# Gated addition by chunk in the last MLP layer, and an output stage of two-tile couples, in a transformer kernel on one core

**Profile.** How to read it: one execution, slowest core, us unless ns; L and a number is a source line. 1 busy time by engine, 2 the same in 40 slices (tenths; PEclk the granted TensorE clock), 3 DMA queues, 4 the chain that set the end, 5 groups by cost and what they waited for, 6 DMA issues and landing times.

```text
span 4617.4 us, 67601 instructions
## 1 busy us (share of the span) xinstructions
PE 4362.3 (94%) x25656; PEld 2583.8 (56%) x25656; DVE 3253.9 (70%) x4408; ACT 2180.8 (47%) x3539; POOL 2723.8 (59%) x1215
## 2 busy tenths in 40 slices
PE   7999999999999999999999999969999897999898
PEld 5455454454554544545545445447777675777665
DVE  5877778778777787787787877546666455666455
ACT  5445444444444444444444444435666344666442
POOL 2767667667676676676776767834454332454332
PEclk7999999999999999999999999989999998999999
DMA  2000000000000000000000000010000100000001
GB/s 77 8 11 7 14 11 5 11 15 7 11 13 8 11 5 11 15 7 11 13 8 11 6 16 5 2 60 1 1 1 1 38 1 19 1 1 1 0 1 37
DMA packets 81402, 55.75 MB, mean 12 GB/s; under 512 B 48532, under 2 KB 71016, under 8 KB 81128
## 3 DMA queue, kind: packets, MB, share of 16 engines
q1 hardware_dynamic: 81128, 51.92, 4.2%
HBM read 30.66 MB, written 4.19 MB: 8 GB/s over the span
## 4 chain that ended last, share of the span: by engine, by line
POOL 46%; PE 20%; issue 20%; ACT 6%; DVE 5%; POOLq 2%; DMA 1%; ACTq 0%; SPq 0%; DVEq 0%
POOL accp L760 42%; PE psum L1758 6%; POOL accp L756 3%; PE psum L1888 2%; PE psum L1804 2%; PE psum L1818 2%; ACT lp L1001 2%; PE psum L1901 2%; PE psum L1795 2%; POOL ug_l L817 1%; DVE hn_h L1421 1%; PE psum L1790 1%; DVE uf L1442 1%; POOLq L753 1%; ACT k_l L991 1%
## 5 line engine op out<-in xcount | busy, mean ns | idle before, releaser
L760 POOL TENSOR_TENSOR accp<-accp,prob 128x1024 f32<-128x1024 f32 x704 | 1767.5, 2511 | 492.4 <-ACT prob L925 413.9
L925 ACT ACTIVATE prob<-psum 128x1024 f32<-128x1024 f32 x1024 | 1020.2, 1024 | 1462.9 <-PE psum L1576 1384.2
L1188 DVE TENSOR_REDUCE mx<-psum 128x1 f32<-128x512 f32 x1984 | 1277.1, 685 | 346.6 <-PE psum L1543 297.7
L1588 PE MATMUL psum<-prob,vv 128*64 128x512 f32 x4096 | 992.3, 605 | 0.0
L1543 PE MATMUL psum<-kh,qh 64*128 64x512 f32 x2048 | 494.8, 473 | 56.7 <-DVE mx L1188 49.0
L1588 PEld LDWEIGHTS psum<-prob,vv 128*64 128x64 f32 x4096 | 248.6, 136 | 490.5 <-issue 424.1
L791 POOL TENSOR_TENSOR lp<-lp,lrcp 128x1024 f32<-128x1024 f32 x128 | 242.3, 1893 | 450.2 <-DVE lrcp L1348 450.2
L1543 PEld LDWEIGHTS psum<-kh,qh 64*128 64x128 f32 x2048 | 205.9, 185 | 523.6 <-DVE mx L1188 442.9
L1576 PE MATMUL psum<-nm,one 64*128 64x512 f32 x2048 | 428.9, 408 | 13.7 <-ACT prob L925 6.2
L1576 PE MATMUL psum<-qh,kh 64*128 64x512 f32 x2048 | 412.6, 391 | 0.0
L1576 PE MATMUL psum<-qh,kl 64*128 64x512 f32 x2048 | 412.2, 391 | 0.0
(11 more groups left out here) (217 smaller groups left out, 6812.8 us busy)
## 6 DMA issues: line engine op xcount, KB each, us to landing
kl<-kl SPq DMA_DIRECT2D x64, 256.0 KB, 3.8
wqk<-L_attn_Wq SPq DMA_DIRECT2D x64, 64.0 KB, 2.0
rot_l<-const_rot SPq DMA_DIRECT2D x2, 2048.0 KB, 8.7
out<-lpT SPq DMA_DIRECT2D x32, 128.0 KB, 1.7
wqkv_l<-L_ffn_wqkv SPq DMA_DIRECT2D x4, 768.0 KB, 9.9
w_l<-L_ffn_w SPq DMA_DIRECT2D x4, 618.0 KB
wqk<-L_attn_Wk SPq DMA_DIRECT2D x32, 64.0 KB, 2.0
wv_p<-L_attn_Wv SPq DMA_DIRECT2D x16, 128.0 KB, 2.2
```

The source lines that it names most:

```text
L760: pool.tensor_tensor(acc_p[cp][:], first[:], prob[kt % PRING][:], ALU.add).then_inc(pool_sum, 1)
L925: act.activation(prob[t % PRING][:], psum[:, S_BANK + 2 * (t % 2):S_BANK + 2 * (t % 2) + 2, :].rearrange("p a b -> p (a b)"), ACT.Exp, sca ...
L1188: dve.tensor_reduce(mx4[:, e, qt, c:c + 1], ps, AX_X, ALU.max).then_inc(ring_free, 1)
L1588: mm = pe.matmul(psum[j * DH:(j + 1) * DH, O_BANK, :], vv[:, kt, s * DH:(s + 1) * DH], prob[t % PRING][:, j * T:(j + 1) * T], start=(kt == ...
```

**Old kernel.**

| quantity | value |
|---|---|
| median of 3 runs | 4617.21 us |
| lowest and highest | 4609.65 and 4619.05 us |
| time of the profiled execution | 4619.22 us |
| its span | 4617.4 us |
| mean granted TensorE clock | 0.976 of full speed |
| busy: TensorE, VectorE, ScalarE, GpSimd | 94%, 70%, 47%, 59% of the span |
| output stores | 32 of 128 KB, 1.7 us median from issue to landing |

**Reference program.**

```python
h = _layernorm(x, axis=-1) * (1 + ca) + sa
x = x + ga * _L0_attn_ref(h, ...)              # 16 heads, full attention
h = _layernorm(x, axis=-1) * (1 + cb) + sb
x = x + gb * _L0_ffn_ref(h, ...)               # two layers

def _layer(x, ...):                            # one of the two layers of _L0_ffn_ref
    ...
    x = x + o @ wo                             # after local attention
    h = shift_token(x)
    h = (h - mu) / jnp.sqrt(var + 1e-05) * lg + lb
    h = h @ w1 + b1
    a, g = jnp.split(h, 2, axis=-1)
    h = a * jax.nn.gelu(g, approximate=False)
    x = x + h @ w2 + b2
    return x
```

**Modification.** In the last layer's MLP VectorE now does the gated addition for a chunk's 512 tokens, in both halves, right after that chunk's residual; a semaphore orders it behind the residual's own write. The four large operations after the last chunk are gone. The output stage works on couples of tiles: four transposes fill one PSUM bank of 512 columns, one copy takes all of it, and one store moves 256 KB. All eight banks and eight places for the copies are used. VectorE copies the couples with even numbers and ScalarE those with odd numbers.

```diff
-        ot_full, ot_tok = sem("ot_full"), sem("ot_tok")
-        stored = [sem(f"stored{i}") for i in range(4)]
+        ot_full, ot_tok = sem("ot_full"), [sem(f"ot_tok{i}") for i in range(2)]
+        stored = [sem(f"stored{i}") for i in range(8)]
...
-        tok_out = [lpT[:, i].rearrange("p s n -> p (s n)") for i in range(4)]
+        tok_out = [lpT[:, 2 * i:2 * i + 2].rearrange("p t s n -> p (t s n)") for i in range(4)]
+        tok_out += [lp[:, 2 * i:2 * i + 2, :].rearrange("p t n -> p (t n)") for i in range(4)]
+        OUT_COUPLES = B * KT // 2
+
+        def copy_out(eng, copy, k):
+
+            eng.wait_ge(ot_full, k + 1)
+            if k >= 8:
+                eng.wait_ge(stored[k % 8], 16 * (k // 8))
+            copy(tok_out[k % 8], psum[:, k % 8, :]).then_inc(ot_tok[k % 2], 1)
...
-            for t in range(B * KT):
-                sp.wait_ge(ot_tok, t + 1)
-                sp.dma_start(out[t // KT, t % KT * P:(t % KT + 1) * P, :], tok_out[t % 4]).then_inc(stored[t % 4], 16)
-            for i in range(4):
-                sp.wait_ge(stored[i], B * (4 * KT))
+            for k in range(OUT_COUPLES):
+                b, at = divmod(k, KT // 2)
+                sp.wait_ge(ot_tok[k % 2], k // 2 + 1)
+                sp.dma_start(out[b, 2 * at * P:2 * (at + 1) * P, :].rearrange("(t p) d -> p t d", p=P),
+                             tok_out[k % 8].rearrange("p (t d) -> p t d", d=D)).then_inc(stored[k % 8], 16)
+            for i in range(8):
+                sp.wait_ge(stored[i], 16 * (OUT_COUPLES // 8))
...
+            for k in range(1, OUT_COUPLES, 2):
+                copy_out(act, lambda dst, src: act.activation(dst, src, ACT.Copy), k)
             phase_end(act, PH_STORE)
...
                     op.then_inc(y_read, 1)
+                    if l == LAYERS - 1:
+                        dve.wait_ge(y_read, m + 2)
+                        b, at = divmod(c, CHUNKS)
+                        for h in range(HALVES):
+                            xs = xT[:, b, h, at * T:(at + 1) * T]
+                            op = dve.scalar_tensor_tensor(xs, xf[:, h, columns(b, at * T, T)], mod[:, 10 + h, b:b + 1], xs, ALU.mult, ALU.add)
+                        op.then_inc(fin_ok, 1)
...
-            for b in range(B):
-                for h in range(HALVES):
-                    op = dve.scalar_tensor_tensor(xT[:, b, h, :], xf[:, h, columns(b, 0, N)], mod[:, 10 + h, b:b + 1], xT[:, b, h, :], ALU.mult, ALU.add)
-                op.then_inc(fin_ok, 1)
-            for t in range(B * KT):
-                dve.wait_ge(ot_full, t + 1)
-                if t >= 4:
-                    dve.wait_ge(stored[t % 4], 16 * (t // 4))
-                dve.tensor_copy(tok_out[t % 4], psum[:, t % 4, 0:D]).then_inc(ot_tok, 1)
+            for k in range(0, OUT_COUPLES, 2):
+                copy_out(dve, dve.tensor_copy, k)
...
-            for t in range(B * KT):
-                b, at = divmod(t, KT)
-                if at == 0:
-                    pe.wait_ge(fin_ok, b + 1)
-                if t >= 4:
-                    pe.wait_ge(ot_tok, t - 3)
-                for h in range(HALVES):
-                    mm = pe.transpose(psum[:, t % 4, h * P:(h + 1) * P], xT[:, b, h, at * P:(at + 1) * P], identf[:])
+            for k in range(OUT_COUPLES):
+                b, at = divmod(k, KT // 2)
+                pe.wait_ge(fin_ok, k // 2 + 1)
+                if k >= 8:
+                    pe.wait_ge(ot_tok[k % 2], (k - 8) // 2 + 1)
+                for t in range(2):
+                    for h in range(HALVES):
+                        cols = slice((2 * at + t) * P, (2 * at + t + 1) * P)
+                        mm = pe.transpose(psum[:, k % 8, (t * HALVES + h) * P:(t * HALVES + h + 1) * P], xT[:, b, h, cols], identf[:])
                 mm.then_inc(ot_full, 1)
```

**Estimate beforehand.** The tail was taken to be bound by TensorE's 64 transposes, transfers nearly keeping pace: 4617.2 less 11 us of tail plus 2.7 us in the loop gives 4609, rounded down to 4608.5 us, range 4602 to 4616.

**Effect.** The edit hardly moved the run time (-0.24%).

The changed kernel took 4604.05 us (median of 11 runs, 4598.83 to 4611.76) against 4615.26 us for the kernel before in as many runs (4609.34 to 4621.96). The ratio is 0.9976, with a 95% interval of 0.9968 to 0.9984: 11.2 us, or 0.24%, faster. The range of 4602 to 4616 us holds the time. The saving by the medians lies just outside the outcome that had been given the highest chance, within 0.2%; the interval of 0.16% to 0.32% holds that bound.

The account below looks back on a forecast made before the run.

Parts of the forecast that it names:

- the outcome that had been given the highest chance: Whole kernel: time within 0.2% of the kernel before, chance 0.48, against 0.44 faster and 0.08 slower.
- Gating moved into the loop: Tail: one chunk's addition of about 1.5 us replaces 9.14 us after the last chunk; TensorE starts at about 4587.6.
- The output stage: Tail: eight full-bank slots end the copies' waits for old transfers; two engines share copies of about 0.7 us each.
- TensorE would set the pace: Tail: 64 transposes at 0.23 us spacing need about 15 us, ending near 4602.6; last copy and transfer follow, to 4606.4.
- what the prediction had put second: Tail: the whole output's packets took 12.8 us, so the transfers can nearly keep pace with the transposes.
- The loop's cost: MLP chunk boundaries: gating delays centring and square, exposing about 0.45 us at six boundaries, 2.7 us given back.
- A rival that one run could not refuse: MLP loop: more VectorE work or traffic costs wherever it stands, chunk periods staying at 28.27 us; no chance given.
- The way to a slower kernel: Loop and tail: 1.5 us exposed at seven boundaries, transfer-bound tail saves only 7 us; 4620.5 us, slower given 0.08.

**Why the prediction was right in kind and its sum too small.**

**The main cause.** The stretch from the last chunk's residual to the end fell from 33.04 to 19.65 us, 13.4 us, and the chunk loop grew by 2.9 us: 10.5 us net, where the measured medians say 11.2. Two causes share the 13.4 us about equally. VectorE's gated addition behind the last residual shrank from 9.14 us to 1.41, the rest having gone into the loop: with the gating by chunk alone the stretch was 26.51 us, 6.5 less. And copies no longer wait for old stores, so the transfers run without pause: with the new output stage alone the stretch was 25.67 us, 7.4 less. The gating paid for its gain with the loop's 2.9 us, so net it is worth 3.7 us and the output stage 7.4. Neither half hides the other.

**Gating moved into the loop: right.** The prediction had one pair of about 1.5 us behind the last residual for the four operations of 9.14 us, and TensorE's start some 3.2 us behind that residual. The pair took 1.41 us, and TensorE started 3.06 us behind it.

**The output stage: the mechanism right, the size off.** The forecast was that each copy of the old stage waited for an old transfer, and that none would any more. Of the old stage's 32 copies only 11 did wait, at least one in each round of four after the first. In the changed kernel none did: the engines' waits of the output stage name TensorE, where before they named stores. The waits, in us in total, times and the longest, first of the kernel before from 4595 to 4617:

```profile
PE psum L1936 <- DVE lpT L1466: 6.7, 8, 2.9
DVE lpT L1466 <- DMA out<-lpT: 5.5, 11, 2.6
```

and of the changed kernel from 4584.9 to 4601:

```profile
ACT lpT L1098 <- PE psum L1950: 9.8, 4, 8.1
...
DVE lpT L298 <- PE psum L1950: 2.7, 4, 1.3
```

That too few places held the old stage was then shown from both sides. With two places of 256 KB, and all else of the new stage kept, the stretch rose from 19.65 to 29.24 us; with the old stage and its four places of 128 KB made eight, it fell from 26.51 to 23.35. Enough places are a necessary condition and not the whole of the gain: of the 6.9 us between the old and the new stage, 3.2 come with more places alone, 2.0 of them because eight places outlast the old stage's slow first round of stores (3.7 to 3.9 us to landing instead of 1.7, for a reason that stays open). The other 3.7 come with couples, full banks, two copying engines and larger places together; their shares were not measured.

**The step that failed: TensorE would set the pace.** The sum took 15 us for the 64 transposes, then a copy of 0.7 and 3.1 us to the end, 18.8 us from TensorE's start. The transposes took 10.05 us, and from TensorE's start to the end passed 16.6 us. The spacing of 0.23 us had been read from eight transposes in 1.97 us without a look at the granted clock of that stretch. The table by stretch shows it (length in us; busy time and number of instructions that touch the stretch, for TensorE, its weight loads, VectorE, ScalarE and GpSimd; granted TensorE clock, DMA share, GB/s), for the kernel before:

```profile
4591.00:4595.50 4.50, 1.66 (x8) 1.26 (x6) 4.50 (x4) 0.00 (x0) 0.00 (x0) 0.50 0.00 0
...
4600.00:4606.00 6.00, 5.16 (x24) 3.06 (x22) 4.13 (x11) 0.00 (x0) 0.00 (x0) 0.74 0.67 220
4606.00:4612.00 6.00, 4.44 (x21) 2.01 (x20) 4.58 (x12) 0.00 (x0) 0.00 (x0) 1.00 0.72 236
```

and for the changed kernel:

```profile
4584.80:4590.00 5.20, 5.20 (x25) 5.20 (x26) 2.04 (x3) 1.19 (x2) 0.00 (x0) 0.50 0.46 150
4590.00:4591.00 1.00, 1.00 (x8) 1.00 (x7) 0.08 (x2) 0.60 (x1) 0.00 (x0) 0.65 0.91 293
4591.00:4595.00 4.00, 3.85 (x36) 3.61 (x34) 3.27 (x5) 2.50 (x5) 0.00 (x0) 1.00 1.01 331
4595.00:4601.00 6.00, 0.00 (x0) 0.00 (x0) 0.14 (x1) 0.48 (x1) 0.00 (x0) 0.71 0.91 302
```

The eight transposes of the estimate ran at a granted clock of 0.50 (1.2 GHz), after 6.37 us in which TensorE had nothing to do. In the changed kernel the first 25 do so too; then, with TensorE busy without a gap, the clock is 1.00 (2.4 GHz), and the transposes start 0.11 us apart instead of 0.21. The smaller part of the error is the 0.23 us itself: at 0.21 the 64 would have taken 13.6 us even at the low clock. So TensorE was done early, and the limit became what the prediction had put second: the transfers, at a share of 1.01 and 331 GB/s, 14.75 us from the first store's issue to the end for packets of 12.8 us. One more trace bears it out: with the gating behind the next chunk's second tile the 64 transposes took 8.84 us, 1.2 less, and the stretch to the end only 0.5 less (19.17 us). The 2.2 us between 18.8 and 16.6 is nearly all that the forecast saving lacked: 8.7 us were forecast and 11.2 measured. The forecast time was 4.4 us too long, because the kernel before also came out 1.9 us faster than the 4617.2 that the sum started from (4615.26).

**The loop's cost: right in size, with one boundary too few.** The prediction had 0.45 us at six boundaries, 2.7 us, and nothing for the last chunk. Measured were 0.34 us at six boundaries, 2.04 us, and 0.87 us in the last chunk, 2.9 in all. That the forecast 2.7 lies so close is partly luck: its one term was too large, and the other was missing. The chain was the forecast one: centring 1.45 us late, square 0.34 us late, TensorE's wait for the squares 0.59 us instead of 0.30. In the last chunk no squares are made, but TensorE comes to its third tile sooner, and the tile's PSUM bank is not free until VectorE has read the first one:

```profile
PE psum L1901 <- DVE uf L1455: 0.6, 1, 0.6
```

This line, of TensorE's waits of the changed kernel from 4559.5 to 4585, has no counterpart in the kernel before. It shows 0.6 of the 0.87 us. Put into VectorE's idle time ahead of the next residual, the same operations cost the loop nothing: 166.77 us for the six periods, as before, and 4600.98 us for the kernel.

**A rival that one run could not refuse.** Put behind the second tile of the next chunk, the gating still cost almost as much (168.46 us for six periods against 168.83 and, before, 166.79). That looked as if VectorE's work had a price anywhere. It was a second collision: the two operations lengthened each other on VectorE and GpSimd (2.43 us for 1.42, 1.56 for 1.28). The Trainium skill, in "SBUF — State Buffer", section "SBUF: two separate sides", describes a port pair of the on-chip memory that a VectorE instruction with two inputs there and a GpSimd instruction that reads there hold in turns, each for its whole length; by that rule the two should delay each other where they meet, and the trace agrees, with the numbers just given. In the idle time ahead of the residual they met as well: the pair kept its 1.39 us, and GpSimd's operation took 1.73 us instead of 1.29. What differs is who waits for it: TensorE's waits for that line were 9.3 us in the layer, against 9.2 before.

**The chances.** The forecast of 8.7 us saved lay just under the bound of 0.2% (9.2 us), and the measured 11.2 just above, with 7.4 to 14.8 as its interval. So the measurement does not settle the side; the 2.2 us of the output stage moved the median over it. The way to a slower kernel had 1.5 us exposed at seven boundaries, 10.5 us, and a tail only 7 us shorter; its terms add up to 4620.7 us, not 4620.5. Measured were 2.9 us more in the loop and 13.4 less in the tail.

**What to carry to other kernels.**

For a ring of stores, reckon the round: all its places' bytes, over the time that one place needs from its copy to its landing, are the most that it can move. Larger stores in fewer places gained nothing here (512 KB took 2.26 us a round in four places and 2.98 in two). Read the granted clock beside any TensorE duration that a sum rests on, since a spacing taken behind an idle stretch can be twice that of a dense one. Work that is moved off a tail into a loop is free only where its engine idles and nobody waits for an engine that it disturbs; both have to be read at the chosen place.

**What the runs showed of the hardware.**

- Transposes alone brought the granted clock from 0.50 to 1.00: TensorE idled until 4584.81, then did nothing but 128x128 float32 transposes without a gap; the clock was 0.50 to 4590, 0.65 over the next microsecond, and 1.00 from 4591 to 4595. The Trainium skill, in "TensorE: Matmul & The Clock Gate", "Part 4: PE-mode transpose", has it that the full clock does not engage for transposes; by that rule all 64 would have kept the spacing of the first ones, about 0.21 us, an estimated 13.6 us in all. The measured 10.05 us decides against it here.
- A store's time grew by far less than its size: a median of 1.7 us from issue to landing for 128 KB with four places, 2.2 us for 256 KB with two. The first three stores of the old stage were slower, 3.3 to 3.5 us, and with all eight places of 256 KB in use landing took up to 3.3 us. The Trainium skill, in "DMA: Bandwidth & Descriptors", section "Anatomy of one DMA — SWDGE (gpsimd) path", which is on transfers that GpSimd issues (these are SyncE's), puts most of a transfer's fixed time in the wait for the write's receipt; a landing time that grows by 0.5 us where the bytes double agrees with a large fixed part, though no run here shows the receipt itself.
- VectorE and GpSimd lengthened each other, and which of the two paid depended on the order. Where VectorE's pair of gating operations began 0.33 us before GpSimd's sum of squares, the pair took 2.43 us instead of 1.42 and the sum 1.56 instead of 1.28; where it began 0.82 us before GpSimd's last operation, the pair kept 1.39 us and that operation took 1.73 instead of 1.29.
